# A transformer block on eight cores: weights cast from f32 to bf16 by the DMA on GpSimd's queue instead of by ScalarE from staging buffers

## The chip, the cores and the metric

One Trainium2 chip, eight cores, one program. The metric is the device time in microseconds of the slowest core, lower is better.

## The reference

For each of four sequences of 2048 tokens and width 2048 (`ln` is a layernorm without learned scale; the weights are f32 in memory):

```python
h = ln(x)
q, k, v = h @ Wq.T, h @ Wk.T, h @ Wv.T            # 16 heads of 128
av = softmax(mask(q @ k.T / sqrt(128))) @ v
out = av * sigmoid(q @ Wgate.T + b)                # per head
x = x + ln(out @ Wo.T)
h = ln(x)
g, u = (h @ Wg.T) * gs, (h @ Wu.T) * us            # 2048 -> 5632
x = x + ln(((silu(g) * u) @ Wd.T) * ds)
```

## The kernel before

Two cores share a sequence: the even core (role A, tag `a`) has the first 9 tiles of 128 tokens, the odd one (role B) the last 7 and projects keys and values for all 16. Each core runs a prologue (layernorm of `x`, transposes, the projections of the first two heads), attention head by head with the projections of the next head woven in, the output projection, the gate and up matmuls of the FFN, and the down projection. Matmuls are in bf16. Every weight block (1 MB of f32, 512 KB for `wd`) is loaded by SyncE's DMA queue into an f32 stage as soon as a stage is free; ScalarE then copies it to its bf16 place, at a fixed position among its other work, once the matmuls that read the old contents are done. A core reads 64 blocks for q, k, v and o, 88 for gate and up, and 88 of half size for down. All q, k and v blocks go to eight buffers `wb`, the gate and up blocks to a ring of six `fw`, the down blocks to a ring `wd` of 12 (role A) or 22 (role B).

Of the kernel before, what the change touches and what calls it, by code (L numbers as in the profile page):

```python
# [109 lines left out]
class RoleA:  # L110
# [14 lines left out]
    HDN = 0  # L125
    WG0, WU0 = 24576, 28672
    FRING = 138240
    XSTG = [165888, 174080]
    FFO = 101376
    WD, NWD = 165888, 12  # L130
    P_AT, AVN_AT, ABSQ_AT = 175104, 181248, 182784
# [5 lines left out]
class RoleB:  # L137
# [14 lines left out]
    HDN = 0  # L152
    WG0, WU0 = 47104, 51200
    FRING = 107520
    XSTG = [136192, 144384]
    FFO = 78848
    WD, NWD = 136192, 22
    P_AT, AVN_AT, ABSQ_AT = 181248, 187392, 105472
# [9 lines left out]
class Prog:  # L168


    def __init__(self, nc, dram, psum, const, sems, role, tag):
        self.nc = nc
        self.d = dram
        self.ps = psum
        self.k = const
        self.q = Queues(sems)
        self.r = role
        self.tag = tag
        self.NT = role.NQ * 128
        self.tok = {}  # L180
        self.part = {p: [] for p in range(6)}
        self.items = []
        self.loaded = []
        self.cast_tok = []
        self.n_dma = 0
        self.memory()
        self.plan_loads()
        self.bf = [[] for _ in range(8)]
        self.x_in, self.x_mv, self.x_cast = {}, {}, {}
        self.h1_v, self.h1_s, self.h1_tr = {}, {}, {}  # L190
        self.p_tok, self.av_tok, self.avn_tr, self.gat_tok = {}, {}, {}, {}
        self.small, self.now, self.rested, self.n_close = [], 0, 0, 0
        self.ring, self.ring_at = [4, 5, 6, 7], 0
# [7 lines left out]
    def memory(self):  # L201
# [23 lines left out]
                  for i in range(PRING)]  # L225
# [4 lines left out]
                    for i, a in enumerate(r.XIN)]  # L230
        self.h1b = [sb(f"h1b{i}", [128, D], BF16, r.H1B + 4096 * i)
                    for i in range(2)]
        self.stg = [sb(f"stg{i}", [128, 2048], F32, STG + 8192 * i)
                    for i in range(2)]
        self.stg += [sb(f"stx{i}", [128, 2048], F32, a)
                     for i, a in enumerate(r.XSTG)]
        self.sth = [sb(f"sth{i}", [128, 1024], F32, STG + 4096 * i)
                    for i in range(4)]
        self.xb = [sb(f"xb{i}", [128, D], F32, a) for i, a in enumerate(r.XB)]
        self.h2b = [sb(f"h2b{i}", [128, D], BF16, a)  # L240
                    for i, a in enumerate(r.H2B)]
# [17 lines left out]

    def load(self):


        if self.n_dma == len(self.items):
            return False
        src, dst, stages, before = self.items[self.n_dma]
        for buf, parts in stages:
            if all(self.part[p] != "busy" for p in parts):
                w = [x for p in parts for x in self.part[p]]  # L270
                t = self.q.dma("Y", buf, src, waits=w)
                for p in parts:
                    self.part[p] = "busy"
                self.loaded.append((buf, parts, t))
                self.n_dma += 1
                return True
        return False

    def pump(self):
        while self.load():  # L280
            pass

    def cast(self, pump=True):

        n = len(self.cast_tok)
        src, dst, stages, before = self.items[n]
        buf, parts, t = self.loaded[n]
        w = [t] + (before() if before else [])
        c = self.q.do("S", lambda e: e.copy(dst, buf), w)  # L289
        for p in parts:  # L290
            self.part[p] = [c]
        self.cast_tok.append(c)
        if pump:
            self.pump()
        return c

    def plan_loads(self):
        d, r = self.d, self.r
        S = [(self.stg[0][:, :], (0, 1)), (self.stg[1][:, :], (2, 3))]
        X = S + [(self.stg[2][:, :], (4,)), (self.stg[3][:, :], (5,))]  # L300
        Q = [(self.sth[i][:, :], (i,)) for i in range(4)]
        self.no = {}
        self.wo_at = [None] * KC

        def add(key, src, dst, stages, before=None):
            self.no[key] = len(self.items)
            self.items.append((src, dst, stages, before))

        def k_(h):
            add(("k", h), d["wk"][h], self.wbuf[h % 2][:, :], S,  # L310
                lambda: [self.tok["k_mm", h - 2]] if h > 1 else [])

        def q_(h):
            add(("q", h), d["wq"][h], self.wbuf[2 + h % 2][:, :], S,
                lambda: [self.tok["q_mm", h - 2]] if h > 1 else [])

        def v_(g, hf):
            add(("v", g, hf), d["wv"][g, :, 8 * hf:8 * hf + 8, :],
                self.wbuf[4 + 2 * (g % 2) + hf][:, :], S,
                lambda: [self.tok["v_mm", g - 2]] if g > 1 else [])  # L320

        n_wo = [0]

        def o_(dst, key):
            kc = n_wo[0]
            n_wo[0] += 1
            self.wo_at[kc] = dst
            add(("wo", kc), d["wo"][kc], dst[:, :], S,
                lambda: [self.tok[key]] if key else [])

        def wo_buf(a):
            return self.sb(f"wo{a}", [128, 2048], BF16, a)

        v_(0, 0), v_(0, 1), k_(0), q_(0), k_(1), q_(1), v_(1, 0), v_(1, 1)
        self.casts = [[] for _ in range(H)]
        early = [wo_buf(a) for a in r.WO_EARLY]
        late = [wo_buf(a) for a in r.WO_LATE]
        first_early = 13 - 2 * (len(early) - 1)
        for s in range(H):
            n0 = len(self.items)  # L340
            if s + 2 < H:
                k_(s + 2)
                q_(s + 2)
            if s // 2 + 2 < NG:
                v_(s // 2 + 2, s % 2)
            if s >= first_early and (s - first_early) % 2 == 0 and early:
                o_(early.pop(0), None)
            if s == 12:
                o_(self.wbuf[4], ("v_mm", 6))
                o_(self.wbuf[5], ("v_mm", 6))  # L350
            if s == 14:
                o_(self.wbuf[6], ("v_mm", 7))
                o_(self.wbuf[7], ("v_mm", 7))
                o_(self.wbuf[0], ("k_mm", 14))
                o_(self.wbuf[2], ("q_mm", 14))
            if s == 15:
                o_(self.wbuf[1], ("k_mm", 15))
                o_(self.wbuf[3], ("q_mm", 15))
                for b in late:
                    o_(b, "proj_end")  # L360
            self.casts[s] = list(range(n0, len(self.items)))
        for i in range(ITN):
            for w, nm in ((0, "wg"), (1, "wu")):
                if i == 0:
                    dst, bf = self.fw0[w], (lambda: [self.tok["proj_end"]])
                else:
                    n = 2 * (i - 1) + w
                    dst = self.fw[n % 6]
                    bf = (lambda i=i, w=w: [self.tok["ffn_mm", i - 3, w]
                                            if i > 3 else self.tok["o_end"]])  # L370
                add((nm, i), d[nm][i], dst[:, :, :], S if i < 2 else X, bf)
        for n in range(DC * WDS):
            add(("wd", n), d["wd"][n // WDS, n % WDS],
                self.wd[n % r.NWD][:, :, :], Q,
                (lambda n=n: [self.tok["wd_mm", n - r.NWD]]
                 if n >= r.NWD else self.part[4] + self.part[5]))

    def cast_to(self, *key):
        while len(self.cast_tok) <= self.no[key]:
# [393 lines left out]
    def prologue(self):  # L773
# [7 lines left out]
        chunks.sort(key=lambda x: (x[1], x[0]))  # L781
        for t in range(4):
            self.load_x(t)
            if t < 2:
                self.load()
        bound = False

        def run(c):
            _, h, kind, i = c
            for x in (self.gen_k if kind == "k" else self.gen_q)(h, i):  # L790
                pass

        self.x_stats(0)
        self.x_stats(1)
        self.scale(0)
        for t in range(r.NK + 1):
# [3 lines left out]
                self.scale(t + 1)  # L800
            if t + 4 < r.NK:
                self.load_x(t + 4)
            if len(self.cast_tok) < 8:
                self.cast(pump=False)
                self.load()
            if t + 2 < r.NK:
                self.x_stats(t + 2)
            if t == 0:
# [59 lines left out]
    def o_norm(self, t, sb, done):  # L868
# [24 lines left out]
            h2[:, :], xb[:, :], ACT.Identity, scale=m3[:, 2:3],  # L893
            bias=m3[:, 4:5]), w)
        self.h2_ok = th
        self.spill[t] = q.dma("GD", self.d["y2"][t], xb[:, :], [ty])
        if t + 2 < r.NQ:
            self.load_xb(t + 2, [self.spill[t], th])

# [65 lines left out]
    def ffn(self):  # L965
# [10 lines left out]
        for n, (i, g) in enumerate(early):  # L976
            self.ffn_one(i, g)
            if n == turn_at:
                self.h2_turn(r.NQ - 1)
        self.ring, self.ring_at = [0, 1, 2, 3, 4, 5, 6, 7], 2  # L980
        self.cast_to("wu", 2)
        for i in range(2):
# [88 lines left out]
    def last_pass(self, bank0):  # L1071
# [4 lines left out]
              for i in range(2)]  # L1076
        held = self.tok["wd_mm", DC * WDS - r.NWD]
        for t in range(2):
            self.load_y(t, [self.cast_tok[-1]])
        f7_free = {}  # L1080
        ds = self.k["ds"][dc % 2]
        for t in range(r.NQ):
# [50 lines left out]
    def build(self):  # L1133
# [8 lines left out]
        for v in self.V:  # L1142
            self.ones_tok = q.do("V", (lambda v=v: lambda e: e.memset(
                v[:, :, 128:129], 2.0))())
        self.part[4] = self.part[5] = "busy"
        self.prologue()
        self.pump()
        self.attention()
        self.tok["att_end"] = (q.one["T"], q.one["T"].val)
        self.out_proj()  # L1150
        self.part[4] = [self.tok["o_end"]]
        self.part[5] = [self.tok["o_end"], self.h2_ok,
                        *self.spill.values()]
        self.pump()
        self.ffn()
        self.down()
        q.put("Y", lambda e: e.nop(), q.finals(), None, 0)
# [38 lines left out]
def build_program():  # L1196
# [23 lines left out]
    }  # L1220
    psum = nc.alloc_psum_tensor("psum", [128, 4096], F32)
    const = constants(nc)
    sems = {"T": 1, "V": 1, "S": 1, "Y": 8, "GD": 4}
    sems = {c: [nc.alloc_semaphore(name=f"c{c}{i}") for i in range(n)]
            for c, n in sems.items()}
    progs = []
# [80 lines left out]
```

How the kernel before makes its waits and increments, by code:

```python
    def replay(self, eng, e):  # L101
        for wl, fn, sub, amt in self.ops[eng]:
            for s, v in wl:
                e.wait_ge(s.sem, v)
            ins = fn(e)
            if sub is not None:
                ins.then_inc(sub.sem, amt)
```

## Time and profile before

| | |
|---|---|
| time, median of 3 | 1805.01 us (1804.53 to 1805.19) |
| time of the profiled execution | 1805.51 us |
| its span, slowest core (core 6, role A) | 1804.0 us |
| spans of the cores of role A | 1799.8 to 1804.0 us |
| spans of the cores of role B | 1792.2 to 1796.3 us |
| busy on core 6: TensorE, ScalarE, VectorE, GpSimd | 1676.2, 714.2, 565.9, 6.7 us |
| DMA on core 6 | 256.01 MB, mean 142 GB/s |

By stretches of core 6 (each row: the stretch in us, its length, busy us of PE, PEld, DVE, ACT and POOL with the number of instructions, granted TensorE clock, busy share of the 16 DMA engines, GB/s). The prologue is the first 115 us, attention goes to about 640, the output projection to 755, the FFN's gate and up to about 1430, down to the end.

```profile
20.00:45.00 25.00, 12.12 (x98) 9.91 (x99) 11.59 (x26) 17.24 (x15) 0.00 (x0) 1.00 0.69 229
45.00:90.00 45.00, 32.83 (x209) 20.66 (x208) 18.08 (x41) 22.16 (x22) 0.00 (x0) 0.81 0.47 143
...
160.00:400.00 240.00, 221.76 (x1806) 159.18 (x1826) 133.91 (x340) 129.01 (x185) 0.00 (x0) 1.00 0.33 115
...
900.00:1440.00 540.00, 539.28 (x3357) 328.20 (x3356) 62.85 (x102) 186.49 (x180) 0.00 (x0) 1.00 0.39 135
1440.00:1780.00 340.00, 333.45 (x3055) 298.62 (x3052) 70.83 (x158) 93.29 (x94) 0.00 (x0) 1.00 0.46 153
```

How to read it: PE is TensorE's matmuls, PEld its weight loads, which overlap them. An engine's idle time matters only where the chain that ends last goes through it. A DMA is issued by a queue (SPq is SyncE's, POOLq GpSimd's) and carried out by the 16 DMA engines that all queues of the core share.

### The profile page before, as it was taken

To read this page: it belongs to the slowest core of one execution; us is meant where nothing else is said; L and a number is where in the kernel's file an instruction comes from. 1 tells how busy PE (TensorE), PEld (TensorE's weight loads), DVE (VectorE), ACT (ScalarE), POOL (GpSimd) and SP (SyncE) were. 2 spreads that over 40 slices of the span, in tenths; PEclk is the share of its full clock that TensorE was granted. 3 is DMA by queue.
4 is the path that set the end of the run, shared out by engine and by line. 5 is a ranking of instruction groups with operands and counts; after the bars stand their busy time and mean duration, and the time that the engine had idled before them with its cause. 6 is when DMAs were issued, how large, how long until landed. Compare 5 with 4: busy or idle time off the path is not lost.

```text
span 1804.0 us, 30338 instructions; the slowest of 8 cores (1792.2 to 1804.0 us)
## 1 busy us (share of the span) xinstructions
PE 1676.2 (93%) x12133; PEld 1148.7 (64%) x12192; DVE 565.9 (31%) x1263; ACT 714.2 (40%) x819; POOL 6.7 (0%) x16
## 2 busy tenths in 40 slices
PE   2789999999998899999999999999999999999993
PEld 2466666666665444566666666666666688888882
DVE  3345555555555566411111111111111011111145
ACT  4446546545556332443333333333333322222223
POOL 0000000000000000000000000000000000000000
PEclk9899999999999899999999999999999999999997
DMA  7423333323333353543344443343342534334457
GB/s 261 142 76 134 117 118 118 118 94 117 141 112 129 146 199 140 195 175 126 135 140 140 141 139 122 137 139 126 133 140 94 181 123 147 139 132 144 133 173 260
DMA packets 43747, 256.01 MB, mean 142 GB/s; under 512 B 4880, under 2 KB 5920, under 8 KB 19536
## 3 DMA queue, kind: packets, MB, share of 16 engines
q1 hardware_dynamic: 42192, 244.34, 39.2%
q0 software_dynamic: 1408, 9.65, 1.3%
q8 instruction: 100, 1.64, 0.4%
q14 instruction: 47, 0.39, 0.1%
HBM read 235.09 MB, written 18.87 MB: 141 GB/s over the span
## 4 chain that ended last, share of the span: by engine, by line
PE 89%; DVE 5%; ACT 3%; issue 2%; DMA 0%; DVEq 0%; POOLq 0%; POOL 0%; ACTq 0%
PE psum L388 87%; PE psum L393 1%; DVE a_V L526 1%; DVE a_yb L1120 1%; ACT a_h1b L436 1%; ACT a_yb L1114 1%; DVE psum L621 1%; DMA gwf<-gwt_d 0%; ACT a_wb L289 0%; DVE a_Bb L558 0%; DVE st L413 0%; DVE a_gat L678 0%; ACT mv L399 0%; DVE std L1103 0%; DVE a_yb L1125 0%
## 5 line engine op out<-in xcount | busy, mean ns | idle before, releaser
L388 PE MATMUL psum<-a_h2T,a_fw 128*128 128x384 bf16 x4128 | 671.3, 326 | 0.0
L388 PEld LDWEIGHTS psum<-a_h2T,a_fw 128*128 128x128 bf16 x4128 | 403.9, 98 | 266.8
L388 PE MATMUL psum<-a_wd,a_hdn 128*128 128x256 bf16 x3168 | 346.2, 273 | 0.7 <-DVE a_hdn L958 0.7
L388 PEld LDWEIGHTS psum<-a_wd,a_hdn 128*128 128x128 bf16 x3168 | 309.9, 98 | 36.9 <-issue 1.0
L388 PE MATMUL psum<-a_h1T,a_wb 128*128 128x384 bf16 x1536 | 294.8, 331 | 21.2 <-ACT a_wb L289 7.0
L958 DVE SCALAR_TENSOR_TENSOR a_hdn<-psum,cf,a_sg 128x384 bf16<-128x384 f32 x132 | 81.3, 616 | 596.0 <-PE psum L388 568.9
L949 ACT ACTIVATE a_sg<-psum,cf 128x384 bf16<-128x384 f32 x132 | 76.5, 581 | 435.4 <-PE psum L388 435.4
L388 PEld LDWEIGHTS psum<-a_h1T,a_wb 128*128 128x128 bf16 x1536 | 147.5, 99 | 111.0 <-issue 29.1
L625 ACT ACTIVATE a_P<-psum 128x512 bf16<-128x512 f32 x192 | 109.3, 572 | 192.3 <-DVE psum L621 177.9
L388 PE MATMUL psum<-a_wb,a_h1T 128*128 128x256 bf16 x1152 | 153.9, 276 | 26.9 <-DVE a_V L526 20.3
L289 ACT CAST a_wd<-a_sth 128x1024 bf16<-128x1024 f32 x88 | 91.2, 1044 | 219.4 <-PE psum L388 153.2
L621 DVE TENSOR_TENSOR psum<-psum,a_Bb 128x384 f32<-128x384 f32 (+3 forms) x240 | 115.3, 481 | 99.5 <-PE psum L388 98.8
L388 PEld LDWEIGHTS psum<-a_wb,a_h1T 128*128 128x128 bf16 x1152 | 108.8, 99 | 49.5 <-issue 34.7
L289 ACT CAST a_wb<-a_stg 128x2048 bf16<-128x2048 f32 x56 | 106.5, 1901 | 0.0
L1056 DVE TENSOR_TENSOR a_ffo<-psum,ds 128x512 f32<-128x512 f32 (+1 forms) x35 | 21.8, 623 | 261.7 <-PE psum L388 261.7
L289 ACT CAST a_fw<-a_stg 128x2048 bf16<-128x2048 f32 x44 | 82.8, 1887 | 0.0
L289 ACT CAST a_fw<-a_stx 128x2048 bf16<-128x2048 f32 x42 | 79.2, 1889 | 0.0
L388 PE MATMUL psum<-a_V,a_P 128*128 128x129 bf16 x720 | 74.5, 225 | 2.5 <-ACT a_P L625 2.4
L388 PE MATMUL psum<-a_wo,a_gat 128*128 128x512 bf16 x277 | 74.4, 386 | 0.5
L388 PE MATMUL psum<-a_wb,a_gat 128*128 128x512 bf16 x285 | 72.6, 379 | 0.2
L388 PEld LDWEIGHTS psum<-a_V,a_P 128*128 128x128 bf16 x720 | 57.6, 101 | 20.3 <-issue 4.5
L388 PE MATMUL psum<-a_qT,a_kT 128*128 128x128 bf16 (+3 forms) x243 | 55.8, 295 | 0.9 <-ACT a_P L625 0.9
(75 smaller groups left out, 816.4 us busy)
## 6 DMA issues: line engine op xcount, KB each, us to landing
a_sth<-wd_d SPq DMA_DIRECT2D x88, 512.0 KB, 4.7
a_stg<-wg_d SPq DMA_DIRECT2D x23, 1024.0 KB, 5.3
a_stg<-wu_d SPq DMA_DIRECT2D x23, 1024.0 KB, 5.2
a_stx<-wg_d SPq DMA_DIRECT2D x21, 1024.0 KB, 5.2
a_stx<-wu_d SPq DMA_DIRECT2D x21, 1024.0 KB, 5.3
a_stg<-wv_d SPq DMA_DIRECT2D x16, 1024.0 KB, 5.3
a_stg<-wk_d SPq DMA_DIRECT2D x16, 1024.0 KB, 5.1
a_stg<-wq_d SPq DMA_DIRECT2D x16, 1024.0 KB, 4.8
```

Of the source, the lines that this page charges most:

```text
L289: c = self.q.do("S", lambda e: e.copy(dst, buf), w)
L388: return self.q.do("T", lambda e: e.matmul(out, lhsT, rhs, start=start, stop=stop, skip_group_check=True), waits, tok)
L393: return self.q.do("T", lambda e: e.transpose(out, src, self.k["idn"][:, :]), waits, tok)
L436: self.x_cast[t] = self.q.do("S", lambda e: e.activation(h1[:, :], x[:, :], ACT.Identity, scale=mv[:, 2:3], bias=mv[:, 4:5]), w)
L526: ev = self.q.do("V", lambda e: e.tensor_copy(dst, src), [t, free, self.ones_tok])
L621: e.tensor_tensor(s, s, src[:, 128 * x:128 * y], ALU.add))(),
L625: te = q.do("S", lambda e: e.activation(p[:, 0:128 * n], self.bank(b, 128 * n), ACT.Exp, scale=CSC), [ta, self.av_tok.get(gi - PRING)])
L949: ts = q.do("S", lambda e: e.activation(sg[:, 0:w], self.bank(out[0], w), ACT.Silu, scale=self.k["gs"][:, i:i + 1]), [tk[0], self.sg_free. ...
L958: tv = q.do("V", lambda e: e.scalar_tensor_tensor(self.hdn[:, a:a + n, i, :], v(self.bank(out[1], w)), self.k["us"][:, i:i + 1], v(sg[:, 0 ...
L1056: ev = q.do("V", lambda e: e.tensor_tensor(self.ffo[:, 2 * p:2 * p + n, dc, :], self.bank(b, 256 * n).rearrange("p (t c) -> p t c", c=256) ...
L1114: ty = q.do("S", (lambda c=c: lambda e: e.activation(yb[:, c], yb[:, c], ACT.Identity, bias=mv[:, 4:5]))(), [t2, self.y_in[t]])
L1120: to = q.do("V", (lambda o=o, k=k: lambda e: e.scalar_tensor_tensor(v(yb[:, o:o + 256 * k]), self.ffo[:, t, o // 256:o // 256 + k, :], mv[ ...
```

## The change

The f32 stages and ScalarE's copies are gone. A call of `cast` now issues one DMA from GpSimd's queue, whose source is the f32 block and whose destination is the bf16 buffer; it waits only for the matmuls that read that buffer's old contents. GpSimd's queue takes these DMAs in order, with eight semaphores. In the prologue the n-th weight also waits for a tile of `x` to have landed. The stores of `y2` move from GpSimd's queue to SyncE's. The loads of `y2` for the last pass no longer wait for the last cast.

```diff
-    def load(self):
-        ...
-                t = self.q.dma("Y", buf, src, waits=w)
-        ...
-    def cast(self, pump=True):
-
-        n = len(self.cast_tok)
-        src, dst, stages, before = self.items[n]
-        buf, parts, t = self.loaded[n]
-        w = [t] + (before() if before else [])
-        c = self.q.do("S", lambda e: e.copy(dst, buf), w)
-        for p in parts:
-            self.part[p] = [c]
+    def cast(self, waits=()):
+
+        src, dst, before = self.items[len(self.cast_tok)]
+        w = list(waits) + (before() if before else [])
+        c = self.q.dma("GD", dst, src, w)
         self.cast_tok.append(c)
-        if pump:
-            self.pump()
         return c
...
-                 if n >= r.NWD else self.part[4] + self.part[5]))
+                 if n >= r.NWD else self.tok["o_rest"]))
...
         for t in range(4):
             self.load_x(t)
-            if t < 2:
-                self.load()
...
+        self.cast([self.x_in[0]])
         self.x_stats(0)
...
-            if len(self.cast_tok) < 8:
-                self.cast(pump=False)
-                self.load()
+            if t < 7:
+                self.cast([self.x_in[t + 2]])
...
-        self.spill[t] = q.dma("GD", self.d["y2"][t], xb[:, :], [ty])
+        self.spill[t] = q.dma("Y", self.d["y2"][t], xb[:, :], [ty])
...
+        self.tok["o_rest"] = [self.h2_tr[r.NQ - 1], *self.spill.values()]
...
-            self.load_y(t, [self.cast_tok[-1]])
+            self.load_y(t, [])
...
-    sems = {"T": 1, "V": 1, "S": 1, "Y": 8, "GD": 4}
+    sems = {"T": 1, "V": 1, "S": 1, "Y": 8, "GD": 8}
```

## Rows read from the trace of the kernel before

**Rows 1.** Waits of TensorE, 0 to 115 us: us in total, times, longest.

```profile
PE psum L388 <- ACT mv L399: 11.1, 3, 5.1
PE psum L388 <- ACT a_wb L289: 7.0, 2, 5.0
```

**Rows 2.** Timeline of ScalarE in the prologue: start, us, instruction.

```profile
30.28 2.10 ACT L436 ACTIVATE a_h1b<-a_xin,mv 128x2048 bf16<-128x2048 f32 x1
32.28 1.89 ACT L289 CAST a_wb<-a_stg 128x2048 bf16<-128x2048 f32 x1
34.06 0.29 ACT L399 ACTIVATE mv<-mv,cf 128x1 f32<-128x1 f32 x1
```

**Rows 3.** DMA issues of the whole kernel: KB each, median us to landing.

```profile
a_sth<-wd_d SPq DMA_DIRECT2D x88, 512.0 KB, 4.7
a_stg<-wg_d SPq DMA_DIRECT2D x23, 1024.0 KB, 5.3
...
y_d<-a_xb POOLq DMA_DIRECT2D x9, 1024.0 KB, 4.5
```

More of the change, by code:

```diff
@@ L127 @@
     FRING = 138240
-    XSTG = [165888, 174080]
     FFO = 101376
@@ L154 @@
     FRING = 107520
-    XSTG = [136192, 144384]
     FFO = 78848
@@ L180, in __init__ @@
         self.tok = {}
-        self.part = {p: [] for p in range(6)}
         self.items = []
-        self.loaded = []
         self.cast_tok = []
-        self.n_dma = 0
         self.memory()
@@ L232, in memory @@
                     for i in range(2)]
[L233 to L238, printed above, removed]
         self.xb = [sb(f"xb{i}", [128, D], F32, a) for i, a in enumerate(r.XB)]
@@ L258, in bank @@
         return self.ps[:, 512 * b:512 * b + n]
-    def load(self):
[L265 to L270, printed above, removed]
-                t = self.q.dma("Y", buf, src, waits=w)
-                for p in parts:
[L273 to L281, printed above, removed]
-    def cast(self, pump=True):
-        n = len(self.cast_tok)
-        src, dst, stages, before = self.items[n]
-        buf, parts, t = self.loaded[n]
-        w = [t] + (before() if before else [])
-        c = self.q.do("S", lambda e: e.copy(dst, buf), w)
-        for p in parts:
-            self.part[p] = [c]
+    def cast(self, waits=()):
+        src, dst, before = self.items[len(self.cast_tok)]
+        w = list(waits) + (before() if before else [])
+        c = self.q.dma("GD", dst, src, w)
         self.cast_tok.append(c)
-        if pump:
-            self.pump()
         return c
@@ L298, in plan_loads, with add @@
         d, r = self.d, self.r
-        S = [(self.stg[0][:, :], (0, 1)), (self.stg[1][:, :], (2, 3))]
-        X = S + [(self.stg[2][:, :], (4,)), (self.stg[3][:, :], (5,))]
-        Q = [(self.sth[i][:, :], (i,)) for i in range(4)]
         self.no = {}
         self.wo_at = [None] * KC
-        def add(key, src, dst, stages, before=None):
+        def add(key, src, dst, before=None):
             self.no[key] = len(self.items)
-            self.items.append((src, dst, stages, before))
+            self.items.append((src, dst, before))
         def k_(h):
-            add(("k", h), d["wk"][h], self.wbuf[h % 2][:, :], S,
+            add(("k", h), d["wk"][h], self.wbuf[h % 2][:, :],
                 lambda: [self.tok["k_mm", h - 2]] if h > 1 else [])
         def q_(h):
-            add(("q", h), d["wq"][h], self.wbuf[2 + h % 2][:, :], S,
+            add(("q", h), d["wq"][h], self.wbuf[2 + h % 2][:, :],
                 lambda: [self.tok["q_mm", h - 2]] if h > 1 else [])
@@ L318, in v_ @@
             add(("v", g, hf), d["wv"][g, :, 8 * hf:8 * hf + 8, :],
-                self.wbuf[4 + 2 * (g % 2) + hf][:, :], S,
+                self.wbuf[4 + 2 * (g % 2) + hf][:, :],
                 lambda: [self.tok["v_mm", g - 2]] if g > 1 else [])
@@ L327, in o_ @@
             self.wo_at[kc] = dst
-            add(("wo", kc), d["wo"][kc], dst[:, :], S,
+            add(("wo", kc), d["wo"][kc], dst[:, :],
                 lambda: [self.tok[key]] if key else [])
@@ L370, in plan_loads @@
                                             if i > 3 else self.tok["o_end"]])
-                add((nm, i), d[nm][i], dst[:, :, :], S if i < 2 else X, bf)
+                add((nm, i), d[nm][i], dst[:, :, :], bf)
         for n in range(DC * WDS):
             add(("wd", n), d["wd"][n // WDS, n % WDS],
-                self.wd[n % r.NWD][:, :, :], Q,
+                self.wd[n % r.NWD][:, :, :],
                 (lambda n=n: [self.tok["wd_mm", n - r.NWD]]
-                 if n >= r.NWD else self.part[4] + self.part[5]))
+                 if n >= r.NWD else self.tok["o_rest"]))
     def cast_to(self, *key):
@@ L1144, in build @@
                 v[:, :, 128:129], 2.0))())
-        self.part[4] = self.part[5] = "busy"
         self.prologue()
-        self.pump()
         self.attention()
@@ L1150, in build @@
         self.out_proj()
[L1151 to L1154, printed above, removed]
         self.ffn()
```

## The prediction

> From 640 us on the kernel is bound by TensorE, which is all but never idle there; the weights arrive in time, and taking copies off ScalarE frees an engine that nothing waits for. The change can pay only in the prologue and, less, in attention.
>
> In the prologue the copies stand in ScalarE's order between the layernorm activations and what the next tile needs: one takes 1.89 us, and the square root behind it, which by order also closes TensorE's wait, comes that much later [rows 2]. TensorE waits 11.1 us for that square root and 7.0 us for the copies themselves [rows 1]. Of these 18.1 us I expect about half back, 8 us; the rest turns into waits for ScalarE's other work or for weights, because a weight's load now starts only when a tile of x has landed. In attention some 56 copies leave ScalarE, but TensorE's waits there are mostly for VectorE; I give that 3 us. At the start of the FFN the second gate block was already in its stage; now its load starts when the output projection ends, needs about 5.3 us plus a start [rows 3], and has some 11 us before it is read: a loss of 0 to 2 us, mostly on cores with slack. Sum: 8 + 3 - 1 = 10 us less.
>
> Landing time on GpSimd's queue was 4.5 us for 1 MB without a cast [rows 3]; the FFN reads its 88 blocks of 1 MB in about 675 us (the stretches of the table), so a load may take up to 7.7 us before TensorE starves.
>
> The strongest way to the other side: a casting DMA, or its issue by GpSimd under VectorE's work, sustains less than that. At 8.5 us for each 1 MB the 88 FFN blocks would cost 70 us, and the kernel would take about 1875 us.
>
> I predict 1795 us, with a range of 1783 to 1812 us. Chances: faster 0.77, within 0.2% 0.07, slower 0.16.

## The result and the profile after

The kernel takes 1787.6 us (median; 1805.0 us before), a ratio of 0.9903 with a 95% interval of 0.9886 to 0.9921: 17.4 us less. The cores of role A went from spans of 1799.8 to 1804.0 us down to 1783.2 to 1786.0 us, those of role B from 1792.2 to 1796.3 us down to 1777.6 to 1785.3 us. By the mean of four cores each, A gained 16.7 us and B 12.5 us (one profiled execution of each kernel), and the two roles now end almost together. Some executions took longer because the cores of one half of the chip had a lower granted clock; all comparisons here are between executions without that.

The page after, of its slowest core (core 2, role A): engines, DMA queues, and the DMA issues that answer to [rows 3].

```profile
span 1786.0 us, 29943 instructions; the slowest of 8 cores (1777.6 to 1786.0 us)
PE 1672.3 (94%) x12192; PEld 1143.9 (64%) x12192; DVE 566.7 (32%) x1263; ACT 358.9 (20%) x579; POOL 128.8 (7%) x247
...
q0 software_dynamic: 34672, 102.99, 34.2%
...
a_wd<-wd_d POOLq DMA_DIRECT2D x88, 256.0 KB, 3.9
a_fw<-wg_d POOLq DMA_DIRECT2D x43, 512.0 KB, 5.3
a_fw<-wu_d POOLq DMA_DIRECT2D x43, 512.0 KB, 6.2
```

ScalarE's busy time fell by half, from 714.2 us (core 6 before) to 358.9 us (core 2 after), for a gain of one per cent: nearly all of it was off the path. In the FFN a DMA that casts took about as long to land as the plain one (median 5.3 us for a gate and 6.2 us for an up block, 5.0 to 5.3 us before; the sizes here count the bf16 written, half of the f32 read). For `wd` it was quicker (3.9 against 4.7 us). In the prologue, where the tiles of `x` share the DMA engines, it was slower: the eight weights landed in 8.7 to 11.2 us by median of their kind on core 2, against 6.3 to 7.3 us before. In the FFN and the down projection TensorE's only listed wait on this core is 0.7 us for VectorE, as before.

Where the time went is seen by cutting each core at two marks, TensorE's first work and the first matmul of the scores. The same view for core 2, before and then after; the columns are those of the table by stretches: the stretch, its length, busy us of PE, PEld, DVE, ACT and POOL, granted clock, DMA share, GB/s.

```profile
21.90:109.05 87.15, 64.26 (x484) 45.25 (x484) 34.24 (x75) 46.95 (x45) 0.00 (x0) 0.94 0.46 158
```

```profile
22.04:96.23 74.19, 60.40 (x483) 43.23 (x484) 33.98 (x75) 33.41 (x37) 4.75 (x9) 0.98 0.62 134
```

On this core the prologue is 13.0 us shorter: 9.1 us of TensorE's idle time (87.15 - 64.26 = 22.9 against 13.8) and 3.9 us of its busy time, for the same matmuls at a higher granted clock. On the four cores of role A it went from 86.7 to 93.5 us down to 72.7 to 77.0 us, by the mean 14.9 us, of which 10.3 us idle and 4.6 us busy time. Core 6, the slowest core before, gained most: 19.8 us. The waits of TensorE on core 2, 0 to 101 us, which answer to [rows 1] (core 2 had the same 11.1 and 7.0 us there, and 26.6 us for `a_h1b`, 21.9 of it before its first work):

```profile
PE psum L352 <- ACT a_h1b L395: 28.9, 5, 22.0
PE psum L347 <- DMA a_wb<-wq_d: 5.9, 2, 5.3
PE psum L347 <- DVE a_Bb L517: 1.2, 1, 1.2
PE psum L347 <- DVE st L372: 1.1, 1, 1.1
```

Both rows of [rows 1] are gone, all 18.1 us. In their place stand 5.9 us for a weight's DMA, 2.2 us more for the scaled tile (6.9 against 4.7 us behind the first) and 1.1 us for the statistics: 18.1 - 9.2 = 8.9 us.

### The profile page after: what moved, and what is told of

Its sections match the earlier page's. It is cut to its first block, busy times and chain, and to the rows that moved or that the text cites. A ratio compares the mean times of both kernels' runs of the same rounds, so it can differ in the third digit from the quotient of the medians.

```text
span 1786.0 us, 29943 instructions; the slowest of 8 cores (1777.6 to 1786.0 us)
## 1 busy us (share of the span) xinstructions
PE 1672.3 (94%) x12192; PEld 1143.9 (64%) x12192; DVE 566.7 (32%) x1263; ACT 358.9 (20%) x579; POOL 128.8 (7%) x247
## 3 DMA queue, kind: packets, MB, share of 16 engines
q0 software_dynamic: 34672, 102.99, 34.2%
## 4 chain that ended last, share of the span: by engine, by line
PE 89%; DVE 5%; issue 2%; ACT 2%; DMA 2%; DVEq 0%; POOLq 0%; POOL 0%; ACTq 0%; SPq 0%
PE psum L347 88%; PE psum L352 1%; DVE a_V L485 1%; DVE a_yb L1078 1%; DMA a_wb<-wq_d 1%; ACT a_yb L1072 1%; DMA a_xin<-x_l 1%; DVE psum L580 1%; ACT a_h1b L395 0%; DMA gwf<-gwt_d 0%; DVE a_gat L637 0%; DVE st L372 0%; DVE std L1061 0%; DVE a_yb L1083 0%; DVE mv L1062 0%
## 5 line engine op out<-in xcount | busy, mean ns | idle before, releaser
L347 PE MATMUL psum<-a_h1T,a_wb 128*128 128x384 bf16 x1536 | 289.4, 327 | 11.2 <-DMA a_wb<-wq_d 5.9
L906 ACT ACTIVATE a_sg<-psum,cf 128x384 bf16<-128x384 f32 x132 | 76.5, 581 | 592.9 <-PE psum L347 592.9
L347 PE MATMUL psum<-a_V,a_P 128*128 128x129 bf16 x720 | 72.7, 222 | 1.0 <-ACT a_P L584 0.9
L347 PE MATMUL psum<-a_qT,a_kT 128*128 128x512 bf16 (+3 forms) x288 | 72.1, 306 | 1.3 <-ACT a_P L584 1.3
L94 POOL DMA_DIRECT2D a_fw<-wg_d x43 | 22.8, 529 | 670.8 <-PE psum L347 516.0
L94 POOL DMA_DIRECT2D a_wd<-wd_d x88 | 46.5, 529 | 299.9 <-PE psum L347 288.8
L347 PEld LDWEIGHTS psum<-a_wb,a_gat 128*128 128x128 bf16 x288 | 28.2, 98 | 34.0
```

Of the source, the lines that this page charges most:

```text
L94: self.put(chan[0], lambda e: e.dma_start(dst, src), w, lane, 16)
L347: return self.q.do("T", lambda e: e.matmul(out, lhsT, rhs, start=start, stop=stop, skip_group_check=True), waits, tok)
L906: ts = q.do("S", lambda e: e.activation(sg[:, 0:w], self.bank(out[0], w), ACT.Silu, scale=self.k["gs"][:, i:i + 1]), [tk[0], self.sg_free. ...
```

## Why a copy of 1.9 us cost 5 us: two traces of the kernel before

ScalarE's timeline of the kernel before, core 2, one round of the prologue:

```profile
54.44 1.01 ACT L459 COPY a_h1T<-psum 128x1024 bf16<-128x1024 bf16 x1 [2.16 <-PE psum L393]
55.35 2.10 ACT L436 ACTIVATE a_h1b<-a_xin,mv 128x2048 bf16<-128x2048 f32 x1
57.35 1.88 ACT L289 CAST a_wb<-a_stg 128x2048 bf16<-128x2048 f32 x1
59.13 0.29 ACT L399 ACTIVATE mv<-mv,cf 128x1 f32<-128x1 f32 x1
```

And TensorE's timeline of the same stretch and of the next two rounds:

```profile
53.29 1.06 PE L393 MATMUL psum<-cb,a_h1b 128*128 128x128 bf16 x16
59.48 4.25 PE L388 MATMUL psum<-a_h1T,a_wb 128*128 128x384 bf16 x16 [5.14 <-ACT mv L399]
...
71.40 5.10 PE L388 MATMUL psum<-a_h1T,a_wb 128*128 128x384 bf16 x16 [5.03 <-ACT a_wb L289]
...
78.98 5.36 PE L388 MATMUL psum<-a_h1T,a_wb 128*128 128x384 bf16 x32
```

TensorE ends the transposes and has nothing to do until the new weight is cast. ScalarE can't start that copy: its order has the eviction of those very transposes (1.0 us) and the scaling of the next tile (2.1 us) first. So TensorE waits for all three, 5.0 to 5.1 us, in three rounds of the prologue; in two others it waits 0.8 and 2.0 us, and these five make the 18.1 us. ScalarE itself stood idle for 2.16 us before that eviction, with nothing to do that its order allowed.

The 16 matmuls behind the two waits shown take 4.25 and 5.10 us, where 32 of them take 5.36 us further on. The granted clock of these stretches tells why (the columns are those of the table by stretches):

```profile
59.40:63.60 4.20, 4.12 (x17) 2.07 (x18) 0.38 (x2) 0.03 (x1) 0.00 (x0) 0.63 0.68 197
71.30:76.30 5.00, 4.90 (x16) 2.39 (x17) 0.38 (x2) 0.16 (x1) 0.00 (x0) 0.51 0.64 187
78.98:84.10 5.12, 5.12 (x36) 3.11 (x33) 3.16 (x6) 4.86 (x4) 0.00 (x0) 1.00 0.00 0
```

## The experiments

### The prologue's weights through stages and ScalarE again

```diff
 (against the kernel after; the first eight weight blocks only)
-        self.cast([self.x_in[0]])
...
-            if t < 7:
-                self.cast([self.x_in[t + 2]])
+            if len(self.cast_tok) < 8:
+                self.copy_in()      # ScalarE, from an f32 stage
+                self.stage()        # SyncE's queue loads the next stage
```

> The kernel after, but the first eight weight blocks (the prologue's) go through two f32 stages and ScalarE's copies again, at their old places; all later ones stay with GpSimd's queue. Main theory (the gain lies in the prologue, where the copies stood between the layernorm's work and TensorE): on role A the prologue is about 87 us long again, from TensorE's first work to the first scores, and the kernel takes 1798 to 1803 us. Rival (the gain lies in the 208 later copies, in attention and behind): it stays at 1787 to 1791 us.

Measured: 1801.0 us, the median of eight executions from 1799.1 to 1802.5 us (the median of all twelve is 1802.1 us). The ratio to the kernel before is 0.9995 with an interval of 0.9959 to 1.003 and counts one execution of 1822.5 us as well. Role A's spans are 1795.3 to 1798.0 us, and core 2 needs 86.7 us from its first work to its first scores. Its waits in the prologue are those of before:

```profile
PE psum L365 <- ACT mv L376: 11.1, 3, 5.1
PE psum L365 <- ACT a_wb L267: 7.0, 2, 5.0
```

The rival falls: eight of 240 blocks carry most of the gain, 13.4 of 17.4 us. (The later ones are 232, not 208 as written above.) The 4 us that are left belong to the later copies.

### The prologue's weights alone by GpSimd's queue

```diff
 (against the kernel before; later blocks stay with stages and ScalarE)
+        self.direct([self.x_in[0]])
...
-            if len(self.cast_tok) < 8:
-                self.cast(pump=False)
-                self.load()
+            if t < 7:
+                self.direct([self.x_in[t + 2]])   # GpSimd's DMA, bf16 in place
```

> The kernel before, but the first eight weight blocks alone are cast by the DMA on GpSimd's queue, paced by the tiles of x as in the kernel after; all later ones go through stages and ScalarE as before. Main theory: the prologue is 74 us on role A and the kernel takes 1790 to 1793 us, most of the gain. Rival: 1801 to 1805 us.

Measured: 1792.5 us, ratio 0.9937 (0.9918 to 0.9957), role A 1786.2 to 1788.7 us, role B 1787.1 to 1789.9 us. Core 2's prologue is 73.8 us. The main theory holds, and the two runs add up roughly: by the means of four cores this part alone gives role A 13.8 us and role B 5.5 us, the other part alone 5.2 and 5.6 us, together 19.0 and 11.1 us where the whole change gave 16.7 and 12.5 us. Each mean is of one execution.

### ScalarE's time put back, without the dependency

```diff
 (against the kernel after)
+            if t < 8:
+                self.q.do("S", lambda e: e.copy(
+                    self.spare_to[:, :], self.spare[:, :]), [self.spare_tok])
```

> The kernel after, with eight copies of 128x2048 from f32 to bf16 of about 1.9 us on ScalarE at the old places of the prologue's casts, whose result nobody reads (nothing of the output changes). This gives back ScalarE's time (15 us) without the wait of TensorE on the copies. If what counted was that TensorE waited for a copy that stood behind a copy, an activation and itself (1.0 + 2.1 + 1.9 us), the kernel stays under 1792 us. If it was ScalarE's time, it is back at 1799 us or over.

Measured: 1787.6 us (1785.5 to 1787.9 us), ratio to the kernel before 0.9907 (0.9883 to 0.9931), which is the time of the kernel after. The copies are there, at the places of the old ones (ScalarE's timeline, core 2):

```profile
48.06 1.01 ACT L420 COPY a_h1T<-psum 128x1024 bf16<-128x1024 bf16 x1 [2.16 <-PE psum L354]
48.97 2.10 ACT L397 ACTIVATE a_h1b<-a_xin,mv 128x2048 bf16<-128x2048 f32 x1
50.96 1.88 ACT L766 CAST a_spare_to<-a_spare 128x2048 bf16<-128x2048 f32 x1
```

The same cut as above, from TensorE's first work to the first scores on core 2:

```profile
21.70:95.20 73.50, 62.64 (x483) 44.20 (x484) 33.77 (x75) 46.60 (x45) 5.29 (x10) 0.95 0.60 136
```

ScalarE is busy for 46.6 us again, and the prologue is no longer than after; on the four cores of role A it took 67.6 to 76.5 us. Its time was not the cost.

### The kernel before, with the copy first in ScalarE's order

```diff
 (against the kernel before)
         for t in range(r.NK + 1):
+            if len(self.cast_tok) < 8:
+                self.cast(pump=False)
             if t < r.NK:
                 self.back(t)
             if t + 1 < r.NK:
                 self.scale(t + 1)
             if t + 4 < r.NK:
                 self.load_x(t + 4)
-            if len(self.cast_tok) < 8:
-                self.cast(pump=False)
-                self.load()
+            if t < 8:
+                self.load()
```

> The kernel before, with one change of order in the prologue: ScalarE does each weight's copy before it evicts the transposes and scales the next tile, not behind them. The same work on every engine, the same stages and queues. If the place of the copies in ScalarE's order is the cause, TensorE's waits for a copied weight (18.1 us with the square root behind it) fall to under 8 us, those for the scaled tile grow by some, and the kernel takes 1794 to 1800 us. If ScalarE's time is the cause, it stays at 1803 us or over.

Measured: 1792.8 us, ratio 0.9941 (0.9921 to 0.996), a little below the range given. Role A's spans are 1779.5 to 1782.3 us, below those of the kernel after; role B, at 1789.7 to 1791.0 us, sets the time. The same cut, core 2, and under it ScalarE's timeline of one round:

```profile
22.20:88.70 66.50, 59.44 (x484) 43.33 (x484) 34.18 (x75) 46.96 (x45) 0.00 (x0) 1.00 0.65 206
```

```profile
51.33 1.90 ACT L289 CAST a_wb<-a_stg 128x2048 bf16<-128x2048 f32 x1 [0.22 <-DMA a_stg<-wq_d]
53.26 1.01 ACT L459 COPY a_h1T<-psum 128x1024 bf16<-128x1024 bf16 x1
54.17 2.10 ACT L436 ACTIVATE a_h1b<-a_xin,mv 128x2048 bf16<-128x2048 f32 x1
```

With ScalarE's work unchanged to 0.01 us (46.96 against 46.95) the prologue fell from 87.15 to 66.50 us on this core, and from 86.7 to 93.5 us down to 66.5 to 69.2 us on the four of role A. TensorE's waits for a copied weight on this core are down to:

```profile
PE psum L388 <- ACT a_wb L289: 1.8, 3, 1.4
```

So the place of the copy in an in-order queue was the cost. This run moves no load to another queue, so it also rules out that the gain needed the tiles of `x` to be rid of the weights in SyncE's queue. An earlier copy also frees its stage earlier for the next load; that is part of this run's gain, and no run separates it.

## What the later copies cost

From the first scores to the first matmul of the down projection, for a core of each role (us; core 2 is role A, core 3 role B, marks read from the traces):

| kernel | later copies by | core 2 | core 3 | core 3: TensorE waits for `P` |
|---|---|---|---|---|
| before | ScalarE | 1313.4 | 1358.4 | 8.5 |
| prologue alone by GpSimd | ScalarE | 1312.8 | 1359.9 | 9.4 |
| copy first | ScalarE | 1312.9 | 1360.2 | 9.2 |
| after | GpSimd's DMA | 1311.6 | 1350.1 | 2.9 |
| prologue by stages again | GpSimd's DMA | 1309.6 | 1351.3 | 3.3 |
| idle copies | GpSimd's DMA | 1309.8 | 1351.2 | 3.3 |

Role A gains 1 to 4 us there, role B 7 to 10 us. The other cores agree: from before to after, the mean of four went from 1312.6 to 1309.8 us in role A and from 1359.9 to 1350.4 us in role B. `P` is the tile of exponentials of the scores. Core 3's waits of TensorE for ScalarE's `P`, in its attention and output projection, before and after:

```profile
PE psum L388 <- ACT b_P L625: 8.5, 8, 1.9
```

```profile
PE psum L347 <- ACT b_P L584: 2.9, 8, 0.7
```

That is 5.6 us of role B's 8.3 us on this core. Its longest such wait was 1.9 us before, as long as one copy. Most of the rest is busy time of TensorE, here too, for the same number of matmuls; why these got faster wasn't followed. Core 3 from the first scores to the down projection, before and after:

```profile
141.95:1500.40 1358.45, 1307.94 (x8689) 776.85 (x8687) 543.06 (x1158) 635.12 (x771) 3.74 (x7) 0.99 0.36 125
```

```profile
138.80:1488.90 1350.10, 1304.94 (x8688) 775.22 (x8686) 542.62 (x1158) 375.85 (x619) 85.64 (x162) 0.99 0.37 71
```

Role B also lost something at its start. TensorE's first work came there at 27.8 to 28.4 us before and at 30.7 to 33.4 us after, by the mean 4.0 us later. Core 3 after, GpSimd and then VectorE:

```profile
9.52 0.68 POOL L94 DMA_DIRECT2D cb<-cb_d  x1 [8.82 <-issue]
```

```profile
19.61 0.23 DVE L1096 CAST gwb<-gwf 128x128 bf16<-128x128 f32 x1 [19.61 <-DMA gwf<-gwt_d]
19.90 0.69 DVE L372 BATCH_NORM_STATS2 st<-b_xin 128x6 f32<-128x512 f32 x1
```

GpSimd issued its first DMA, of a constant, at 9.5 us instead of 3.2 us. VectorE's cast of the constant `gwf`, loaded just behind, came at 19.6 instead of 8.0 us. The statistics of the first tile of `x`, which had started at 15.8 us before, stood behind that cast in VectorE's order and started at 19.9 us. It is the same cost as that of the copies, in another queue. Why GpSimd starts late isn't shown: on role B it did so in every kernel whose later weights it loads (8.8 to 11.5 us), less in the one in which it loads the first eight only (6.5 to 7.4 us), and not where it loads no weights (3.2 to 3.3 us).

## Why the prediction was right, and which of its terms were not

The forecast was 1795 us, 10 us less, from a shorter prologue (8 us), attention (3 us) and a small loss at the start of the FFN (1 us). The time is 1787.6 us, 17.4 us less: right in direction and in where the gain lies, and within the range, but short. The range of 1783 to 1812 us holds the time before as well, so lying within it says little.

**The main cause of the gain** is that in the prologue TensorE no longer waits for weights copied by ScalarE. Those copies stood in ScalarE's order behind the eviction of the last transposes and the scaling of the next tile, so that a copy of 1.9 us kept TensorE waiting for up to 5.1 us; of the 18.1 us that TensorE waited so, three waits of 5.0 to 5.1 us were 15.3 us. With the first eight weights alone cast by the DMA and all others as before, the kernel took 1792.5 us; with those eight alone put back to stages and copies it took 1801.0 us. It was not ScalarE's time: eight copies of the same size at the same places, for which nobody waits, left the kernel at 1787.6 us. It was their place: the kernel before, with nothing changed but the copy moved ahead of the eviction and the scaling, had a prologue of 66.5 instead of 87.2 us on a core of role A, with the same 47 us of work on ScalarE.

**The prologue was mis-sized: 8 us forecast, 13.0 us measured on core 2, 14.9 us by the mean of role A's four cores.** The prediction let about half of the 18.1 us of waits come back as others (half is 9 us; it counted 8). That half was fair as a size, though no row of its own stood behind it: on core 2, 9.2 us came back, 5.9 us of it as waits for weights whose load starts only once a tile of `x` is in, and TensorE's idle time fell by 9.1 us. What it said of the mechanism was incomplete: it counted what comes late by the copy's own 1.89 us, where the copy came late by the 3.1 us of eviction and scaling ahead of it as well. Put at nothing was that the matmuls behind a long idle stretch of TensorE were slow. 16 matmuls of 128x384 took 4.25 and 5.10 us behind waits of 5 us, at a granted clock of 0.63 and 0.51 in these stretches, and 2.76 us elsewhere, also behind a wait of 2.0 us, at a clock of 1.00; the granted clock of the whole prologue was 0.94 before and 0.98 after, and TensorE's busy time for the same matmuls fell by 3.9 us (4.6 us by the mean of four). A granted clock of 1 is the upper of its two levels, 2.4 GHz, and 0.5 the lower, 1.2 GHz; the rows give the mean over a stretch.

**The later copies were mis-sized for role B: 3 us forecast, 8.3 us measured on core 3, 9.5 us by the mean of four** (2.8 us for role A) from the first scores to the down projection. The prediction read the waits of one core, of role A, where ScalarE's `P` is waited for 3.3 us. Role B has more score matmuls (544 against 288); there TensorE waited 8.5 us for `P` (the exponentials of the scores), and 2.9 us after. In the six kernels that were run, this wait on core 3 was 8.5 to 9.4 us wherever ScalarE made the later copies, and 2.9 to 3.3 us wherever the DMA did. This matters for the sum, since the slowest core sets the time: with the prologue's change alone, role B's cores had spans of 1787.1 to 1789.9 us, and the kernel took 1792.5 us.

**The loss at the start of the FFN (0 to 2 us) didn't come.** On none of the eight cores does TensorE wait for a gate or up block, though the load of the second pair now starts only when the output projection ends. On core 2 six blocks are issued there one behind the other, and they landed later and later, from 7.3 us for the first to 22.1 us for the sixth; but the first was read 10.5 us after its issue. The prediction's 5.3 us "plus a start" was low, its 11 us was right, and the slack covered the difference.

**The rival, a casting DMA too slow for the FFN's 7.7 us a block, was wrong.** The blocks landed in 5.3 to 6.2 us, by median, and their DMA queue took 34% of the 16 engines' time over the span. An issue cost GpSimd about 0.53 us each, in attention under VectorE's work as well as in the FFN. The Trainium skill's page "SBUF — State Buffer" warns in "SBUF: two separate sides" that descriptor writing on GpSimd stalls while VectorE holds the shared port in its fast two-port modes; no issue here shows it: those into the attention buffers took 527 to 567 ns. Whether VectorE used such a mode beside them isn't in the record. By the page "DMA: Bandwidth & Descriptors" of the same skill ("Anatomy of one DMA — SWDGE (gpsimd) path"), an estimate for 1 MB is 2.0 + 2.4 = 4.4 us, taking the bytes of the f32 source. The measured median landings of the casting blocks are 1 to 2 us above it; 1 MB without a cast from the same queue took 4.5 us.

**A loss that the prediction didn't have:** on role B TensorE's first work came 4.0 us later, by the mean of four cores. GpSimd issued the constants' DMAs at 9.5 instead of 3.2 us (core 3), and VectorE's cast of one of them, ahead of the first layernorm's statistics in its order, held these back from 15.8 to 19.9 us. With the first eight weights back on stages and the later ones cast by the DMA, it was so as well, so it isn't tied to the path of the prologue's weights. Why GpSimd starts later stays open.

Open too are how much of the prologue would be left if weights weren't paced by the tiles of `x`, and whether casting by DMA together with other orders would beat 66.5 us. Neither was tried.

## What to carry to other kernels

Price an instruction that another engine waits for by everything ahead of it in its own in-order queue, not by its duration; then ask first whether moving it earlier is enough, since here a reordering gave the cores of one role more than taking the work away (spans of 1781 against 1785 us by the mean of four), though not the kernel, whose time was then set by the other role (1792.8 against 1787.6 us). When half of an engine's busy time can be removed, look for the few instructions that something waits for, and read a core of every role. Where the granted clock is low behind a wait, add the slow matmuls that follow it.

## What the runs showed of the hardware that was not expected

A DMA that casts f32 to bf16 costs the DMA engines little more than the plain one of the same source: on core 2 the packets of the two data queues took 42.0% of the 16 engines' time (34.2 + 7.8) against 40.7% before (39.4 + 1.3), which is 750 against 733 us of the span. Its packets are counted by the bytes written: 153 MB in all moved by the page after, against 256 MB before, with 235 MB read from HBM in both.
